# A post-norm recurrent block: the order of the products and the size of the early part in the last block

**Profile.** The page is one execution under the profiler, slowest core; times in us unless marked ns, Lnnn a source line. Parts: engine busy times, 40 slices in busy tenths (PEclk is TensorE's granted clock), DMA queues, the critical chain, the costliest instruction groups (busy, mean ns, idle before and its releaser), DMA issues.

```text
span 290.6 us, 20784 instructions
## 1 busy us (share of the span) xinstructions
PE 261.4 (90%) x8644; PEld 127.8 (44%) x8644; DVE 185.4 (64%) x840; ACT 109.5 (38%) x614; POOL 14.5 (5%) x54
## 2 busy tenths in 40 slices
PE   8899999999999999999999989999989999989995
PEld 5344444444444444444444444444444444444455
DVE  2356666676666676666676666676666676667644
ACT  2333334333333433333433333433333343343342
POOL 3000000000000000000000000000000000000022
PEclk9999999999999999999999999999999999999999
DMA  2310000240000000000000000000000000000000
GB/s 75 101 41 6 12 14 11 54 182 0 9 9 9 9 9 0 9 9 9 9 9 0 9 9 9 9 9 0 9 9 9 9 9 0 9 9 9 9 14 23
DMA packets 6355, 5.44 MB, mean 19 GB/s; under 512 B 705, under 2 KB 5954, under 8 KB 6210
## 3 DMA queue, kind: packets, MB, share of 16 engines
q1 hardware_dynamic: 5906, 4.98, 5.5%
q10 hardware_dynamic: 432, 0.20, 0.2%
HBM read 3.08 MB, written 2.10 MB: 18 GB/s over the span
## 4 chain that ended last, share of the span: by engine, by line
PE 60%; ACT 28%; issue 10%; DVE 0%; POOL 0%; POOLq 0%
ACT h L338 28%; PE pre_odd L395 26%; PE pre_even L395 26%; PE gate_ps L395 5%; PE warm_ps L395 1%; PE down_ps L395 1%; PE up_ps L395 0%; PE mix_even L425 0%; POOL root L314 0%; POOLq L951 0%; PE up_ps L432 0%; PE mix_even L395 0%; PE pre_odd L432 0%; PE warm_ps L432 0%; PE mix_odd L395 0%
## 5 line engine op out<-in xcount | busy, mean ns | idle before, releaser
L338 ACT ACTIVATE h<-pre_odd 128x8 f32<-128x8 f32 x260 | 46.1, 177 | 88.0 <-PE pre_odd L395 88.0
L338 ACT ACTIVATE h<-pre_even 128x8 f32<-128x8 f32 x251 | 44.5, 177 | 84.8 <-PE pre_even L395 84.8
L395 PE MATMUL pre_odd<-h,wc 128*32 128x8 f32 x2080 | 64.7, 187 | 12.7
L395 PEld LDWEIGHTS pre_odd<-h,wc 128*32 128x32 f32 x2080 | 41.2, 108 | 78.9 <-ACT h L338 76.8
L395 PE MATMUL pre_even<-h,wc 128*32 128x8 f32 x2008 | 62.4, 187 | 12.6
L395 PEld LDWEIGHTS pre_even<-h,wc 128*32 128x32 f32 x2008 | 39.5, 108 | 77.7 <-ACT h L338 76.1
L395 PE MATMUL up_ps<-x_T,wgu 128*32 128x128 f32 x744 | 37.7, 274 | 0.0
L395 PE MATMUL down_ps<-wd,hid 128*32 128x128 f32 x744 | 37.3, 274 | 0.0
L395 PE MATMUL gate_ps<-x_T,wgu 128*32 128x128 f32 x744 | 29.4, 274 | 0.0
L773 DVE SCALAR_TENSOR_TENSOR gt<-th,gate_ps 128x384 f32<-128x384 f32 x31 | 17.2, 554 | 16.4 <-ACT th L343 16.3
L343 ACT ACTIVATE th<-gate_ps 128x128 f32<-128x128 f32 x93 | 25.3, 272 | 0.0
(11 more groups left out here) (153 smaller groups left out, 261.3 us busy)
## 6 DMA issues: line engine op xcount, KB each, us to landing
out<-y SPq DMA_DIRECT2D x32, 64.0 KB, 1.6
x_sb<-x_t SPq DMA_DIRECT2D x1, 1536.0 KB, 6.5
wgu_int<-w_gate_up SPq DMA_DIRECT2D x1, 384.0 KB, 3.1
x_sb<-x_t SPq DMA_DIRECT2D x1, 256.0 KB, 2.9
wd_int<-w_down SPq DMA_DIRECT2D x1, 192.0 KB, 2.4
wc<-w_chain SPq DMA_DIRECT2D x2, 64.0 KB, 2.4
wo<-w_out SPq DMA_DIRECT2D x1, 128.0 KB
x_sb<-x_t SPq DMA_DIRECT2D x1, 128.0 KB, 2.8
```

What stands on the lines that cost most here:

```text
L338: nc.scalar.activation(h[:, parity, i * BATCH:(i + 1) * BATCH], z(k, i, parity), TANH).then_inc(h_ready, 1)
L395: last = nc.tensor.matmul(out[c:c + COLS, :], lhsT[:, c:c + COLS], rhs, start=start, stop=stop, skip_group_check=True)
```

**Starting point.**

| what | before |
|---|---|
| median time | 291.56 us |
| profiled execution, its own time | 291.88 us |
| span of the profile | 290.6 us |
| TensorE products busy | 261.4 us (90%) |
| VectorE busy | 185.4 us (64%) |
| ScalarE busy | 109.5 us (38%) |
| GpSimd busy | 14.5 us (5%) |
| granted TensorE clock, mean | 0.998 |
| chain that ended last: recurrence products, even and odd | 26% and 26% |
| chain that ended last: recurrence tanh | 28% |

**Reference program.**

```python
def attn(x, Wi, bi, Ws, bs, Wo, bo, A, B, C):     # x: 8 x 512 x 128
    u = x @ Wi.T + bi
    sp = x @ Ws.T + bs
    def step(state, inp):                          # 512 steps, state 8 x 128
        u_t, sp_t = inp
        state = tanh(state @ A.T + u_t @ B.T) + sp_t
        return state, state @ C.T
    ys = scan(step, zeros, (u, sp))
    return ys @ Wo.T + bo

def ffn(x, w_gate, w_up, w_down):                  # int weights, scaled by 1/127; hidden 384
    gate, up = x @ wg.T, x @ wu.T
    return (silu(gate) * up) @ wd.T

x = layernorm(x + attn(x, ...))
x = layernorm(x + ffn(x, ...))
```

**Change tried.** The early part becomes 64 columns (steps 0 to 7) and the late part 64. The early sum's product moves from slot 9 to slot 8, and what hangs on it (the mean's product, the roots' product, the early gate products) moves up by one slot each; the early up products move from behind the last step into slot 15. The down products of block 30 are split: the first tile goes ahead of the late gate products, the other two behind the late up products. The late up products lie in two banks now, and the roots' product stands ahead of the third of them; VectorE waits for that third tile on its own. Some products change between four pieces and two.

```diff
--- before.py
+++ after.py
@@ -38,7 +38,7 @@
             (X_EARLY * BLK, SEQ * BATCH)]
 
 
-EARLY = 72
+EARLY = 64
 LATE = BLK - EARLY
 EPS_COLUMN = (D * EPS) ** 0.5
 WARM = 512
@@ -164,7 +164,9 @@
         early_roots = mix_bank[1][:, D:D + EARLY]
         late_roots = mix_bank[1][:, 2 * D:2 * D + LATE]
         late_gate = pre[1][:, 0:HT * LATE]
-        late_up = mix_bank[0][:, 2 * D:2 * D + HT * LATE]
+
+        late_up_first = pre[0][:, 2 * D:2 * D + LATE]
+        late_up = mix_bank[0][:, 2 * D:2 * D + (HT - 1) * LATE]
         last_down = warm_ps
 
 
@@ -612,61 +614,66 @@
                     gate(LAST - 1, 0)
                     gate(LAST - 1, 1)
                 if i == 8:
+                    mm(last_sum_T[:, 0:EARLY], WoC_T[:], early_h, start=False,
+                       stop=True).then_inc(sum_T_ready, 1)
                     gate(LAST - 1, 2)
                 if i == 9:
-                    mm(last_sum_T[:, 0:EARLY], WoC_T[:], early_h, start=False,
-                       stop=True).then_inc(sum_T_ready, 1)
                     up(0)
                 if i == 10:
-                    up(1)
-                    mm_rows(late_sum, row0[:], out_bias[:], LATE, start=True, stop=False)
-                if i == 11:
                     pe.wait_ge(early_squares_ready, 1)
                     mm_rows(early_mean, early_squares, mean_col[:], EARLY, start=True,
                             stop=True).then_inc(early_mean_ready, 1)
+                    up(1)
+                if i == 11:
                     up(2)
+                    mm_rows(late_sum, row0[:], out_bias[:], LATE, start=True, stop=False)
                 if i == 12:
                     mm_rows(late_sum[:, 0:D], late_x, mix_x_T[:], LATE, start=False, stop=False)
+                    pe.wait_ge(root_ready, 3)
+                    spread_roots(early_roots, 2, EARLY, mm_halves).then_inc(roots_spread, 1)
                 if i == 13:
-                    pe.wait_ge(root_ready, 3)
-                    spread_roots(early_roots, 2, EARLY, mm).then_inc(roots_spread, 1)
-                if i == 14:
                     residual(LAST - 1)
                     mm_rows(late_sum[:, 0:D], late_h, WoC_T[:], COLS, start=False, stop=True)
-                if i == 15:
+                if i == 14:
                     pe.wait_ge(x1T_copied, LAST + 1)
                     for j in range(HT):
                         last = early(gate_ps, gate_w[j], j, mm)
                     last.then_inc(gate_ready, 1)
-                    mm(last_sum_T[:, EARLY:done], WoC_T[:], h[:, 1, EARLY:done], start=False, stop=True)
+                if i == 15:
+                    mm_halves(last_sum_T[:, EARLY:done], WoC_T[:], h[:, 1, EARLY:done], start=False, stop=True)
+                    pe.wait_ge(hid_ready, LAST)
+                    for j in range(HT):
+                        last = early(up_ps, up_w[j], j, mm_halves)
+                    last.then_inc(up_ready, 1)
 
             pe.wait_ge(h_ready, SEQ)
             mm_rows(late_sum[:, 0:D], late_h, WoC_T[:], LATE, start=False, stop=True,
                     first=COLS).then_inc(mix_ready, 1)
             mm(last_sum_T[:, done:BLK], WoC_T[:], h[:, 1, done:BLK], start=False,
                stop=True).then_inc(sum_T_ready, 1)
-            pe.wait_ge(hid_ready, LAST)
-            for j in range(HT):
-                last = early(up_ps, up_w[j], j, mm_halves)
-            last.then_inc(up_ready, 1)
+
+            def last_down_30(j):
+                return mm(down_ps[:, 0:D], hid[:, j, :], wd[:, j * D:(j + 1) * D], start=False,
+                          stop=(j == HT - 1))
+
+            last_down_30(0)
+
 
             pe.wait_ge(sum_T_copied, 1)
             for j in range(HT):
                 last = late(late_gate, gate_w[j], j)
             last.then_inc(late_gate_ready, 1)
             pe.wait_ge(squares_ready, 1)
-            for j in range(HT):
-                last = late(late_up, up_w[j], j)
-            last.then_inc(up_ready, 1)
+            late(late_up_first, up_w[0], 0).then_inc(up_ready, 1)
+            late(late_up, up_w[1], 0)
             pe.wait_ge(root_ready, 4)
-            spread_roots(late_roots, 3, LATE, mm_halves).then_inc(roots_spread, 1)
+            spread_roots(late_roots, 3, LATE, mm).then_inc(roots_spread, 1)
+            late(late_up, up_w[2], 1).then_inc(up_ready, 1)
+            last_down_30(1)
+            last_down_30(2).then_inc(down_ready, 1)
             pe.wait_ge(last_eps_ready, 1)
             mm_halves(last_down[:, D:D + 1], late_last, last_eps[:], start=True, stop=True)
             mm_halves(last_down[:, 0:D], x1_last, ident, start=True, stop=False)
-            for j in range(HT):
-                last = mm(down_ps[:, 0:D], hid[:, j, :], wd[:, j * D:(j + 1) * D],
-                          start=False, stop=(j == HT - 1))
-            last.then_inc(down_ready, 1)
             for j in range(HT):
 
 
@@ -919,7 +926,8 @@
             dve.wait_ge(up_ready, LAST + 2)
             nc.vector.nop(nofuse=True)
             dve.wait_ge(roots_spread, 2)
-            late_up_tiles = late_up.rearrange("p (j n) -> p j n", j=HT)
+            late_ups = (late_up_first.rearrange("p (j n) -> p j n", j=1),
+                        late_up.rearrange("p (j n) -> p j n", j=HT - 1))
             parts = (slice(0, 1), slice(1, HT))
             for p in parts:
                 roots = late_roots.unsqueeze(1).to_broadcast([D, p.stop - p.start, LATE])
@@ -927,9 +935,13 @@
                                         ALU.mult).then_inc(gate_scaled, 1)
             both = []
             for n, p in enumerate(parts):
+                if n:
+
+                    dve.wait_ge(up_ready, LAST + 3)
+                    nc.vector.nop(nofuse=True)
                 dve.wait_ge(gate_scaled, n + 1)
                 both.append(signal(nc.vector.tensor_tensor(both_late[:, p, :], gate_late[:, p, :],
-                                                           late_up_tiles[:, p, :], ALU.mult)))
+                                                           late_ups[n], ALU.mult)))
             for n, p in enumerate(parts):
 
                 dve.wait_ge(dve_step, both[n])
```

**Outcome.** The edit hardly moved the run time (+0.21%).

The changed kernel takes 292.26 us (median of 16 runs, 292.02 to 292.49) against 291.65 us of the kernel before (16 runs beside them, 291.42 to 291.80). The ratio is 1.0021 with a 95% interval of 1.0014 to 1.0028: 0.61 us slower, and outside the range of 291.3 to 291.85 us.

What follows compares the result with a forecast made beforehand. The bound was taken as the tanh and product chain, 0.54 us a step, until the last recurrence step. Behind it -0.02 (wait), -0.03 (roots) and +0.07 (columns) made about +0.02 us, no change: 291.58 us, range 291.3 to 291.85.

Steps and rivals of the forecast that it cites:

- no step slips: Recurrence slots: early gate products, 0.41 us of weight loads, move from slot 15 to 14 and fit; no 0.54 us step slips.
- about the same issue time: Last block's sum products, which the copy waits for, stand behind up instead of gate products, of about equal issue time.
- The danger I had named: Slot 10 wait for squares or slot 12 wait for root late: recurrence stalls 0.6 us, 292.2 us; chance of slower 0.04.
- The early up products leave the tail, but the late gate products still wait for the copy: Behind the last step: removing 0.45 us of up weight loads gains only 0.00 to 0.02 us, as the copy wait remains.
- The late roots' product passes an up tile and comes sooner by 0.12 us: Before gate_late: roots' product saves about 0.12 us, late gate and raw copy grow about 0.04 each; booked as -0.03 us.
- 72 more columns cost 0.07 us: VectorE, gate_late to the end of hid_last: six operations take 72 more columns at about 1 ns each, +0.07 us.
- Taking block 30's down products off the end frees nothing: After hid_last: block 30's power on GpSimd, ended 288.18, comes no sooner; last block's squares at 288.04; neither path freed.

**Why the prediction was wrong.**

The prediction was "no change", 291.58 us; the kernel became 0.61 us slower, 292.26 us. What follows measures the tail: the stretch from the recurrence product of slot 12 of the last block to the end of block 31's output on VectorE, 7.24 us before and 7.92 us after. A product is cut into pieces on TensorE, two of 64 output rows or four of 32; that number of rows is the piece width. A slot is the stretch between two steps of the recurrence, in which TensorE does other products.

**The main cause is the alternation of piece widths on TensorE.** The change made some products in two pieces of 64 output rows beside others in four of 32, in slots 12 and 15 and at the end. At each alternation the next weight load waits, until 0.06 to 0.08 us before the modelled end of the last matmul of the old width; with slot 12 all in pieces of 32, the load behind the same matmuls started 0.35 us ahead of their end. Of the 0.68 us by which the tail grew, 0.58 lie in the three stretches with these alternations and 0.10 in VectorE's and ScalarE's work on the larger late part. With the widths made like their neighbours' and all the moves kept, the kernel took 291.34 us beside 291.25 us of before, and 0.54 of the tail's 0.68 us came back. In the kernel before, two such alternations added alone, with nothing moved, lengthened the tail by 0.23 us.

The Trainium skill, on the page "TensorEngine Tiling (Array Packing)", section "Tiling Modes" under Key Properties, says that changing the tiling mode, not just the tile, drains TensorE. The traces agree: in the eight kernels traced, TensorE changes between pieces of 32 and 64 rows 44 times, 39 of the loads begin 0.07 us before the modelled end of the last matmul, and the other five begin later because they wait for a copy. I call this wait a drain. The page gives no figure; here a pair of drains on the path took 0.13 us in slot 12 and 0.21 us at the end, and slot 15 lost 0.25 us, of which 0.18 were two drains and 0.07 a slower issue of the wide loads.

**The step of the prediction that failed** is the one that priced the moved products by the time of their own weight loads and put the places where the width changes at nothing, without a reason. From it came "no step slips" for slot 12, "about the same issue time" for the products ahead of the last sum, and a last stretch that would end as before. The runs showed 0.59 us in its place: 0.13 in slot 12, 0.25 in slot 15 and 0.21 at the end, each got back when the pieces of that place alone were made as narrow as their neighbours.

Point by point:

- **"No step slips", because the products put into a slot fit beside it: wrong by 0.13 us.** I took a slot to hold what its weight loads add up to. The slot 12 step took 0.67 us instead of 0.54, because the 64-row loads of the product that spreads the early norm's roots had to wait for the 32-row matmuls ahead of them, and the recurrence product behind them then began late. With that product alone in four pieces the step was 0.54 us again. The danger I had named, that the root comes late from GpSimd and gives 292.2 us, did not occur: the root was there 0.35 us before the loads began. That 292.2 us is near the result is chance.
- **"The last block's sum products stand behind up products of about the same issue time": wrong by 0.26 us.** It was the largest single loss. The up products that came into slot 15 were in two pieces of 64, and I priced only their loads. The 64-row loads started 0.12 us late, behind the drain of the recurrence product, took 0.56 us instead of 0.49, and the 32-row sum products behind them waited another 0.06 us. With the work of slot 15 alone in four pieces the stretch from the last tanh to the copy of the late sum was 0.77 us (0.76 before, 1.02 changed).
- **"The early up products leave the tail, but the late gate products still wait for the copy": right.** From the copy's start to the late gate loads it was 0.27 us before and 0.28 after. The removed work had been hidden beside the copy.
- **"The late roots' product passes an up tile and comes sooner by 0.12 us": wrong, and without use.** Its loads began 1.01 us after the copy instead of 0.96, because it waits for the root from GpSimd and now for a drain as well: the root came 0.89 us after the copy's start (0.88 before), so hardly anything could be gained. Even where its loads began at 0.95, gate_late, VectorE's first operation on the late gate, did not move, for it also follows ScalarE's copy raw_gate: raw_gate's end stands 0.17 us before gate_late in the kernel before, in the changed one and in the one with all widths repaired. The two prices in this term, twice 0.04 us more and 0.12 us less, make -0.04 and not the -0.03 us that was booked; gate_late against the copy in fact came 0.03 us later.
- **"72 more columns cost 0.07 us": right.** The stretch from gate_late to the end of hid_last, the last hidden tile, grew from 1.08 to 1.15 us, and the larger late gate and its copy gave 0.03 more. With 64 columns alone the kernel's tail was 0.10 us longer and its time not measurably different.
- **"Taking block 30's down products off the end frees nothing": right in the sum, wrong in the path.** Block 30's power on GpSimd was said to follow hid_last and so not to come sooner. It did come sooner, 1.07 us behind hid_last's end instead of 1.26. Before the change, block 30's statistics had followed its down products on TensorE (modelled end 286.95 us, statistics from 287.02) and not hid_last (end 286.92). In the changed kernel GpSimd then idles 0.35 us for the last block's sum of squares from ScalarE, and this sum sets the end. It came 0.2 us later, since the move left two small products of the last block in 64-row pieces, the eps column and the x1 term, between block 30's and the last block's down products, both of 32 rows: two drains close ahead of the last down products, where there had been none after hid_last began. With eps and x1 alone in four pieces the stretch behind hid_last was 2.08 us again (2.29 changed, 2.09 before).

What the moves bring when their widths are repaired is nothing: 7.38 us of tail, against 7.34 with the 64 columns alone. Repaired one at a time the three places give 0.59 us back, together 0.54. Of the 0.05 us between, 0.04 lie in slot 13 of the run with all widths repaired, whose step took 0.59 us; one profile does not settle why.

**What to carry to other kernels.**

When products are moved in TensorE's program, look at the piece width of what comes before and behind, and not only at the sum of the issue times: keep products of one width together, and give a small product the width of its neighbours even if that means twice the instructions. In a timeline a row of weight loads shows its piece width as the second number of "128*32" or "128*64". A width other than that of the row before, with idle time put down to "issue" ahead of it, is the sign of a drain. And before crediting a product that comes sooner, look up everything else its reader waits for, here a copy on another engine.

**What the runs showed of the hardware.**

- Two pieces of 64 rows were not quicker than four of 32 in mixed company. In slot 15 the sum and three up products, 56 and 64 columns wide, took 0.56 us of weight loads in halves (16 instructions) and 0.49 us in quarters (32 instructions).
- A change between 32 and 64 rows held the load back in all eight traces: 39 of the 44 loads behind such a change began 0.07 us before the modelled end of the last matmul, the other five later, since they waited for a copy. A change from 32 to 24 rows did not: in the kernel before, the first load of a 24-row piece starts at 283.95 us, 0.19 us ahead of the modelled end of the 32-row matmul before it.
- The drain runs to just before the modelled end of the last matmul, and it cost more behind long matmuls. In slot 15 of the changed kernel, behind recurrence products of 8 columns, the next load began 0.17 us after theirs began, and 0.01 us after their last had ended; in slot 12, behind products of 128 columns, it began 0.20 us after the last load had ended.
- The releaser named beside a wait can hide it. In the changed kernel the idle 0.17 us ahead of the last down products is put down to hid_last, but with eps and x1 in four pieces, and so no drain there, they started 0.25 us sooner against it.
